# One attention-and-FFN kernel on one core: the division of the probabilities, the last attention steps and |w1| rearranged

## The edit

Four things change. POOL divides three of the four blocks of a tile, and DVE the fourth, right behind the reciprocals; PE's transpose waits for both. POOL normalises tiles 0 to 7 in place of 0 to 9; tiles 8 and 9 get their deviation singly, and DVE normalises them. In steps 16 and 17 PE's list has another order (p is transposed ahead of x), and the last four steps of DVE's list are written out in another order. |w1| is made in four parts between DVE's first copies of the spread, where it was made in steps 7 to 10.

```diff
@@ -76,7 +76,7 @@
 GROUPS = [(0, 2), (2, 5), (5, 8), (8, 11), (11, 14), (14, 16)]
 ROUNDED_BY_VECTOR, ROUNDED_BY_SCALAR = (0, 1, 2), (3, 4, 5)
 
-SHORT_NORM = QTILES - 6
+SHORT_NORM = QTILES - 8
 NORM_BY_SCALAR = (QTILES - 4, QTILES - 3, QTILES - 2)
 LAST = QTILES - 1
 
@@ -328,6 +328,7 @@
         ct_done, weff_done, w2_step, w1max_done, embed_taken, bn_step, stats_ready, ln_ready, txt_step = (
             sem(n) for n in ("ct_done", "weff_done", "w2_step", "w1max_done", "embed_taken", "bn_step", "stats_ready", "ln_ready", "txt_step"))
         rstd_done, table_done, spread_by_vector, last_lnt_taken, w2_ready = (sem(n) for n in ("rstd_done", "table_done", "spread_by_vector", "last_lnt_taken", "w2_ready"))
+        last_quarter_divided = sem("last_quarter_divided")
         s_taken, rden_done, h1_by_vector = (sem(n) for n in ("s_taken", "rden_done", "h1_by_vector"))
         bn2_step, stats2_ready, w2max_done, xln_by_vector, xext_done, scale_step, cs_step, pow2_step, w1_positive, w1max_row, w1inv_step, w1q_done, x_by_vector, b2_rest_done, b2_ready = (
             sem(n) for n in ("bn2_step", "stats2_ready", "w2max_done", "xln_by_vector", "xext_done", "scale_step", "cs_step", "pow2_step", "w1_positive", "w1max_row", "w1inv_step", "w1q_done", "x_by_vector", "b2_rest_done", "b2_ready"))
@@ -482,7 +483,7 @@
 
             def divide(i):
                 pool.wait_ge(rden_done, i + 1)
-                pool.tensor_tensor(prob[:, i % 3, :, :], prob[:, i % 3, :, :], rden[:, i % 2, :].rearrange("p (n a) -> p n a", a=1).to_broadcast([128, 4, KEYS]), ALU.mult).then_inc(p_divided, 1)
+                pool.tensor_tensor(prob[:, i % 3, 0:3, :], prob[:, i % 3, 0:3, :], rden[:, i % 2, 0:3].rearrange("p (n a) -> p n a", a=1).to_broadcast([128, 3, KEYS]), ALU.mult).then_inc(p_divided, 1)
 
             def normalise_tile(n):
                 if n >= 4:
@@ -735,6 +736,7 @@
 
             def transpose_p(i):
                 pe.wait_ge(p_divided, i + 1)
+                pe.wait_ge(last_quarter_divided, i + 1)
                 if i >= 1:
                     pe.wait_ge(pt_taken, i)
                 for n in range(4):
@@ -778,7 +780,12 @@
                         pe.wait_ge(spread_by_vector, taken_by("vector", len(SPREAD)))
                         keep_clock(7, WARM_D[1])
 
-                for stage, lag in ((residual, 4), (score, 0), (project, 4), (weigh_values, 3), (transpose_x, 7), (transpose_p, 2)):
+                stages = ((residual, 4), (score, 0), (project, 4), (weigh_values, 3), (transpose_x, 7), (transpose_p, 2))
+                if step == QTILES:
+                    stages = ((residual, 4), (project, 4), (weigh_values, 3), (transpose_p, 2), (transpose_x, 7))
+                if step == QTILES + 1:
+                    stages = ((residual, 4), (project, 4), (transpose_p, 2), (weigh_values, 3), (transpose_x, 7))
+                for stage, lag in stages:
                     if 0 <= step - lag < QTILES and not (stage is score and 2 <= step <= 3):
                         stage(step - lag)
                 if step == QTILES + 1:
@@ -1098,8 +1105,21 @@
                 else:
                     dve.tensor_copy(spread_dest(kind, part), spread_src(kind, part, bank)).then_inc(spread_by_vector, 1)
 
+            def column_maximum(c):
+                dve.wait_ge(ld_w1t, 16)
+                dve.tensor_reduce(w1max[:, c:c + 1], w1t_sb[:, c, :], AX.X, ALU.max, apply_absolute_value=True).then_inc(w1max_done, 1)
+
+            def positive_w1(n):
+                dve.wait_ge(ld_w1, 16)
+                part = w1_sb[:, FK * EMB // 4 * n:FK * EMB // 4 * (n + 1)]
+                dve.scalar_tensor_tensor(out=part, in0=part, scalar=-1.0, in1=part, op0=ALU.mult, op1=ALU.max).then_inc(w1_positive, 1)
+
+            quarter = 0
             for j in range(BEFORE_SCORES):
                 take_spread(j)
+                if SPREAD[j][2] == "vector" and quarter < 4:
+                    positive_w1(quarter)
+                    quarter += 1
 
 
             dve.wait_ge(ld_rpb, 16)
@@ -1121,21 +1141,15 @@
                 if i >= 2:
                     dve.wait_ge(p_divided, i - 1)
                 dve.reciprocal(rden[:, i % 2, :], sums[:, i % 2, :]).then_inc(rden_done, 1)
+                dve.wait_ge(rden_done, i + 1)
+                dve.tensor_scalar(prob[:, i % 3, 3, :], prob[:, i % 3, 3, :], rden[:, i % 2, 3:4], None, ALU.mult).then_inc(last_quarter_divided, 1)
 
             def weight_extras(i):
                 if i <= 1:
-
-                    dve.wait_ge(ld_w1t, 16)
-                    dve.tensor_reduce(w1max[:, i:i + 1], w1t_sb[:, i, :], AX.X, ALU.max, apply_absolute_value=True).then_inc(w1max_done, 1)
+                    column_maximum(i)
                 if i == 2:
                     dve.wait_ge(w1max_done, 2)
                     dve.reciprocal(small[:, 3, :], w1max[:, :]).then_inc(w1max_done, 1)
-                if 6 <= i < 10:
-
-                    dve.wait_ge(ld_w1, 16)
-                    part = w1_sb[:, FK * EMB // 4 * (i - 6):FK * EMB // 4 * (i - 5)]
-                    dve.scalar_tensor_tensor(out=part, in0=part, scalar=-1.0, in1=part, op0=ALU.mult, op1=ALU.max).then_inc(w1_positive, 1)
-
 
             def stats2(i):
                 if i == LAST:
@@ -1167,17 +1181,32 @@
                         cols = slice(TILE * first, min(TILE * last, TOKENS))
                         dve.tensor_reduce(xmins[:, :, n:n + 1], xt[:, :, cols], AX.X, ALU.min).then_inc(xext_done, 1)
 
-            for step in range(LAST + 4):
+            for step in range(LAST):
                 if 1 <= step <= 2:
                     take_spread(BEFORE_SCORES + step - 1)
                 for stage, lag in ((bias_and_max, 0), (add_embedding, 4), (denominators, 1), (weight_extras, 1), (stats2, 4), (normalise2, 5), (save_xt, 7), (extrema, 8)):
                     if 0 <= step - lag < QTILES:
                         stage(step - lag)
 
+            bias_and_max(LAST)
+            denominators(LAST - 1)
+            save_xt(LAST - 7)
+            stats2(LAST - 4)
+            normalise2(LAST - 5)
+            denominators(LAST)
+            stats2(LAST - 3)
+            save_xt(LAST - 6)
+            normalise2(LAST - 4)
+            extrema(LAST - 8)
+            extrema(LAST - 6)
+            stats2(LAST - 2)
+            save_xt(LAST - 5)
+            stats2(LAST - 1)
+            save_xt(LAST - 4)
+            extrema(LAST - 4)
             stats2(LAST)
             save_xt(LAST - 3)
             save_xt(LAST - 2)
-            extrema(LAST - 4)
             normalise2(LAST)
             extrema(LAST - 2)
             save_xt(LAST - 1)
```

## The program it belongs to

```python
h = concat([patch_embed(x), text_embed(x_txt)], axis=1)          # 16 x 126 x 192
h = h + attn(layernorm(h))
h = h + ffn(layernorm(h))

# attn: window of 5 x 5 over (batch, token), 4 heads
xs = gelu(linear(...))
logits = q @ k_window + rpb_bias
p = exp(logits - max);  p = p / p.sum()                          # softmax: the division that is split
out = (p @ v_window) @ proj_w.T + proj_b;  out = out @ fc2_w.T + fc2_b

# ffn: scales are powers of two found from the data
max_weight = abs(w1).max(axis=0);  cs = 2 ** round_ln(abs(x).max(axis=(0, 1)) ** 0.5 / max_weight ** 0.5)
xq = fq_act_asym(x / cs)                                         # needs min and max over all x
h1 = gelu(xq @ fq_weight(w1 * cs).T + b1)                        # fq_weight: row maxima of |w1 * cs|
out = fq_act_asym(fq_act_sym(h1) @ fq_weight(w2).T + b2)
```

## The kernel as it stood

| | us |
|---|---|
| median of 3 runs | 145.12 (143.58 to 147.52) |
| the profiled execution's own time | 145.56 |
| its span in the profile | 143.8 |
| busy: PE / DVE / ACT / POOL | 120.7 / 112.5 / 88.0 / 66.6 |
| chain that ended last: DVE / PE / POOL / ACT / issue | 34% / 30% / 17% / 10% / 6% |

### Profiler output for the unedited kernel

The page is one execution under the profiler, slowest core; times in us unless marked ns, Lnnn a source line. Parts: engine busy times, 40 slices in busy tenths (PEclk is TensorE's granted clock), DMA queues, the critical chain, the costliest instruction groups (busy, mean ns, idle before and its releaser), DMA issues.

```text
span 143.8 us, 3482 instructions
## 1 busy us (share of the span) xinstructions
PE 120.7 (84%) x1197; PEld 90.1 (63%) x1197; DVE 112.5 (78%) x438; ACT 88.0 (61%) x253; POOL 66.6 (46%) x103
## 2 busy tenths in 40 slices
PE   6999998999998999979999879897979969893100
PEld 6689997455776656647777568786324669692000
DVE  3047778768589788996878986989999989689792
ACT  4001223786568999975899948651899908900380
POOL 5011175103703559999799984108990005920000
PEclk9999999999999999995999999999999999999555
DMA  4899996000000000000000000000000000000057
GB/s 127 278 346 406 256 242 230 4 0 0 2 5 0 7 0 2 5 0 5 0 9 0 5 0 0 0 7 0 0 0 0 0 0 5 0 0 0 0 185 246
DMA packets 4468, 8.52 MB, mean 59 GB/s; under 512 B 507, under 2 KB 2651, under 8 KB 4452
## 3 DMA queue, kind: packets, MB, share of 16 engines
q1 hardware_dynamic: 4308, 7.73, 17.3%
q10 hardware_dynamic: 144, 0.59, 1.1%
HBM read 6.77 MB, written 1.55 MB: 58 GB/s over the span
## 4 chain that ended last, share of the span: by engine, by line
DVE 34%; PE 30%; POOL 17%; ACT 10%; issue 6%; POOLq 1%; ACTq 1%; DVEq 0%
DVE hmaxs L1264 8%; POOL arena_b L485 6%; POOL xln L490 5%; PE PS L597 5%; ACT arena_b L914 3%; PE PS L681 3%; PE PS L583 3%; PE PS L848 3%; PE PS L674 3%; POOL rstd L498 2%; ACT arena_a L978 2%; PE PS L667 2%; DVE bn L1012 2%; DVE ymins L1308 2%; DVE arena_c L1160 2%
## 5 line engine op out<-in xcount | busy, mean ns | idle before, releaser
L914 ACT ACTIVATE arena_b<-arena_a,negmax 128x128 f32<-128x128 f32 x64 | 25.0, 396 | 1.7 <-DVE negmax L1111 1.6
L485 POOL TENSOR_TENSOR arena_b<-arena_b,rden 128x512 f32<-128x512 f32 x16 | 16.6, 1038 | 10.8 <-DVE rden L1123 10.7
L583 PE MATMUL PS<-ones 128*128 128x128 f32 x136 | 19.5, 298 | 1.4 <-POOL spread L433 1.1
L583 PEld LDWEIGHTS PS<-ones 128*128 128x128 f32 x136 | 17.9, 210 | 2.2 <-POOL spread L433 1.1
L1111 DVE CUSTOM_DVE_ANT_0 arena_a<-PS,arena_g 128x128 f32<-128x128 f32 x64 | 14.9, 286 | 4.9 <-PE PS L714 3.9
L597 PE MATMUL PS<-wp_sb,arena_a 128*128 128x192 f32 (+1 forms) x84 | 15.6, 341 | 0.0
L978 ACT ACTIVATE arena_a<-PS,w_sb,gscale 128x512 f32<-128x512 f32 (+3 forms) x15 | 13.9, 1025 | 2.5 <-PE PS L818 2.5
L597 PEld LDWEIGHTS PS<-wp_sb,arena_a 128*128 128x128 f32 (+1 forms) x84 | 12.9, 180 | 1.8 <-issue 1.4
L1264 DVE TENSOR_REDUCE hmaxs<-arena_a 128x1 f32<-128x1024 f32 (+5 forms) x9 | 13.5, 1542 | 0.1
L529 POOL TENSOR_SCALAR arena_h<-arena_c,xsc,xs 96x512 f16<-96x512 f32 (+1 forms) x5 | 10.3, 2072 | 6.9 <-DVE xs L1235 6.9
L875 ACT ACTIVATE std<-mv,eps_ln 128x1 f32<-128x1 f32 (+2 forms) x8 | 2.4, 294 | 17.6 <-DVE mv L1014 17.6
(11 more groups left out here) (210 smaller groups left out, 267.2 us busy)
## 6 DMA issues: line engine op xcount, KB each, us to landing
arena_a<-in_patches SPq DMA_DIRECT2D x6, 384.0 KB, 8.3
out<-arena_c SPq DMA_DIRECT2D x4, 288.0 KB, 2.3
w_sb<-in_w SPq DMA_DIRECT2D x1, 579.0 KB, 17.8
wp_sb<-in_wp ACTq DMA_DIRECT2D x1, 576.0 KB, 4.1
arena_f<-in_w SPq DMA_DIRECT2D x1, 576.0 KB, 13.2
arena_g<-in_w1t SPq DMA_DIRECT2D x1, 576.0 KB, 15.3
hid_sb<-in_hid SPq DMA_DIRECT2D x1, 545.5 KB, 8.4
arena_b<-in_ids SPq DMA_DIRECT2D x1, 385.0 KB, 11.5
```

The lines of the kernel that those rows point to most:

```text
L485: pool.tensor_tensor(prob[:, i % 3, :, :], prob[:, i % 3, :, :], rden[:, i % 2, :].rearrange("p (n a) -> p n a", a=1).to_broadcast([128, 4 ...
L583: pe.matmul(PS[:, bank, 0:128], ones[:, :], ones[:, :], start=True, stop=True)
L914: act.activation(prob[:, i % 3, n, :], biased[:, i % 2, n, :], ACT.Exp, bias=negmax[:, i % 2, n:n + 1], scale=-1.0, accum_out=sums[:, i % ...
```

## Forecast, written ahead of the run

No single engine was taken to bound the attention's steps: the limit moves from POOL's chain of waits to PE, then the order of DVE's and PE's lists. 0.5 + 0.6 + 1.3 = 2.4 us gave 142.7 us, range 139.8 to 146.0.

## Timing with the edit

Run time went up by 1.1%.

| | before | after |
|---|---|---|
| median of 19 runs each, us | 145.51 (143.56 to 149.31) | 146.17 (145.60 to 146.92) |
| ratio of the times, 95% interval | | 1.0106 (1.007 to 1.0142) |
| the profiled execution's own time, us | 145.56 | 145.98 |
| its span, us | 143.8 | 144.2 |
| busy PE / DVE / ACT / POOL, us | 120.7 / 112.5 / 88.0 / 66.6 | 118.5 / 120.7 / 88.3 / 62.0 |

The change made the kernel about 1% slower. POOL's busy time fell by 4.6 us and DVE's rose by 8.2.

A forecast was written before the change was run, and what follows sets the result against it.

The forecast's parts named there:

- The division: POOL's division in the attention's tiles: three of four blocks save 0.26 us, four times on the path; half counted, 0.5 us.
- The clock: Attention's steps: denser steps may keep the granted clock from falling, which cost 1.7 us; 0.6 us counted.
- The last steps: Tail behind 83.4 us: reordered DVE and PE lists cut waits and a collision, 2.7 us in all; 1.3 us counted.
- way to slower: Where POOL comes first in half of 16 tiles, DVE grows to 3.2 us and bounds: 5.6 us, giving 150.7 us.

## Review

### Why the prediction was wrong

The main cause of the measured outcome, 146.17 us against 145.51 (ratio 1.0106), is the quarter of the division on VectorE. It starts on the same signal as GpSimd's division of the other three blocks. Where GpSimd stood waiting for that signal, the two began within 0.05 us of each other, and in six of seven such tiles VectorE's quarter took 0.95 us instead of 0.29, because it ended only behind the division. With the whole division put back on GpSimd the kernel took 142.73 us; with GpSimd's division made to wait for the quarter, and nothing else altered, 142.67. So the meeting costs about 3.5 us. The rest of the change wins 2.85 us on the median of the kernel before beside it (145.58), and 1.0 us on those of its executions that kept the higher clock (143.7).

The prediction was 142.7 us, about 2% faster, from three terms:

- **The division: 0.5 us won.** This is the step that failed. It saw the collision (normalising on VectorE took 1.09 us beside a division and 0.37 alone) but let it eat half of GpSimd's saving of 0.26 us a tile. The bill goes to VectorE instead: six of 16 tiles, 0.66 us each (0.95 - 0.29), 4.0 us on an engine that, with four of these stalls counted as busy, had 13.65 of 14.0 us taken between 46 and 60 us. The term came out as a loss of 3.4 us (146.17 - 142.73). GpSimd's own saving was a little smaller than counted, 0.21 us a tile (1.04 to 0.83), and with the collision avoided it bought nothing over a whole division on GpSimd that these runs can tell (142.67 against 142.73).
- **The clock: 0.6 us won by denser steps.** The effect came, larger than counted, and not for that reason. Of 19 executions of the kernel before, made beside the experiments, twelve took about 145.6 us at a mean granted clock of 0.95 and seven about 143.7 us at 0.96. The profiled one is of the first kind: its clock was at 0.50 from about 65.0 to 68.5 us. All 19 executions of the kernel after were at 0.966 to 0.972, so up to 1.9 us, the distance of the two kinds, were won here. The steps ahead were not denser on the whole: TensorE was busy for 11.24 of the 14.0 us from 46 to 60 us after, and for 13.52 before. What differed is one short stretch: from 61.5 to 63.0 us TensorE was busy for 0.69 us in the kernel before and for all 1.50 after. Moving |w1| alone, which the prediction counted as nothing, made that 1.03 us, kept the clock at 1.00 in the profiled execution, and took the kernel from 145.65 to 143.63 us. |w1| had stood in steps where VectorE and GpSimd meet, 1.02 us beside a division at its worst. That the short stretch decides over the clock was not shown, and the kernel before reaches 143.7 us in some executions with |w1| unmoved.
- **The last steps: 1.3 us won.** This term failed too: nothing was won. Put into the kernel before alone, the new order gave a ratio of 0.9981 (0.9932 to 1.003); 1.3 us would be 0.991. The stretch from the last division to the end is 10.12 us after and 10.20 before. TensorE no longer waits 0.79 us for a saved x but 1.09 for the last division, and VectorE's idle time of 1.20 us, which lay ahead of the last sums but one and not of the last, as the prediction had it, is 1.16:

```profile
84.82 0.66 PE L743 MATMUL PS<-ident,arena_b 128*128 128x128 f32 x4 [1.09 <-POOL arena_b L486]
...
88.10 0.36 DVE L1160 BATCH_NORM_STATS2 bn<-arena_f 128x6 f32<-128x192 f32 x1 [1.16 <-ACT arena_f L941]
```

Left out of the sum altogether were tiles 8 and 9, which go from GpSimd's normalising to VectorE's. Alone they are worth a ratio of 0.9923 (0.9879 to 0.9967), about 0.6 us at a like clock. In the whole change they also leave GpSimd idle ahead of the divisions of tiles 13 and 14, so that two more quarters meet a division, as the traces read. With the quarter put alone into the kernel before, four quarters were long, and the kernel was at a ratio of 1.0042 (0.9988 to 1.0096). That is no proof that four cost nothing: most of its executions were spared the fall of the clock, and beside the executions of the kernel before at the higher clock they are about 1.4 us slower.

The prediction's way to slower had the mechanism: VectorE stalls through divisions and becomes the bound. It counted eight stalls, 5.6 us; six came, 4.0 us. It was given a chance of 15% for slower by over 2%; the outcome lies within 2%, which had 45%, and it does so because the rest of the change won back most of what the quarter cost. What would have told the failure from the forecast was in the trace of before: for six divisions GpSimd sat idle until the reciprocals came, 10.7 us in all, and in each such tile both engines would start together. Four of the six long quarters are among them; in the other two such tiles, 0 and 10, both engines did start together after the change, but the quarter took 0.29 us.

### What to carry to other kernels

When work of one engine is split between VectorE and GpSimd on one signal, look at which divisions, or whatever is split, GpSimd already waits for: those are the ones that can meet, and here in six of eight meetings the shorter operation ended only behind the longer one. Order the two by a wait, the short one first (one line here, 3.5 us), before judging the split. And where a VectorE operation on SBUF that may run anywhere stands in such steps, consider moving it to where TensorE sets the pace. Here it ran slower there (up to 1.21 us for 0.44), while TensorE was busy for all 8.0 us of that stretch. And before two medians are compared, look at the granted clock of each execution: here the kernel before had two kinds of executions 1.9 us apart, and a part of the change that cost 1.4 us beside one kind seemed to cost nothing.

### What the runs showed of the hardware that was not expected

Which engine is held is not told by the order of the records: VectorE's quarter is recorded 0.04 us ahead of GpSimd's division at tile 1 (46.32 and 46.36 us) and waits for it. In eight of 16 tiles the two are recorded within 0.05 us, the quarter first each time: in six VectorE was held, for 0.66 us, and in two, tiles 0 and 10, GpSimd was, for 0.09. At tile 0:

```profile
43.61 0.29 DVE L1145 TENSOR_SCALAR arena_b<-arena_b,rden 128x128 f32<-128x128 f32 x1
43.66 0.92 POOL L486 TENSOR_TENSOR arena_b<-arena_b,rden 128x384 f32<-128x384 f32 x1 [5.39 <-DVE rden L1143]
```

GpSimd's two kinds of operation also act differently: VectorE's quarter was held by the division (two operands from SBUF) and hardly by the normalising (one operand with two scalars a row): 0.28 to 0.36 us at tiles 5, 6, 8, 9, 11 and 12, where it fell beside that.

Less work on TensorE ahead did not bring the fall of its clock here: the kernel with the quarter alone had TensorE busy for 11.27 of the 14.0 us from 46 to 60 us and no fall near 65 us, the kernel before 13.52 of 14.0 and a fall to 0.50 from about 65.0 to 68.5 us.
